# One-hots, sums and loads in the two tails of a graph kernel dealt anew among VectorE, ScalarE and GpSimd

## The diff under test

In both tails VectorE adds each bank from PSUM to `acc` itself, two steps behind the one-hot that it has just made. ScalarE copies nothing; it makes the second one-hot of the steps 0, 1 and 2 of each set, as 1 - (r - c)^2 with the negative part cut off (r the row's number, c the column's), in two activations: square, then positive part. VectorE makes the first one-hot of each step and the second one of step 3. GpSimd adds nothing; it issues the loads that ScalarE's queue issued.

```diff
-        moved = {1: work[:, 0:8 * Q * R].rearrange("p (k q r) -> p k q r", q=Q, r=R),
-                 3: work[:, 3072:3072 + 8 * Q * R].rearrange("p (k q r) -> p k q r", q=Q, r=R)}
+        squares = {k: work[:, o:o + 3 * WIN // 2].bitcast(BF16).rearrange("p (n c) -> p n c", n=3) for k, o in ((1, 0), (3, 3072))}
...
-            def late_adds(p):
-
-                with pool.Fori(EARLY // 2, SETS // 2) as i:
+            def late_loads(p):
+
+                all_stored(pool, p)
+
+                def turn(i):
                     for v in range(2):
-                        for n in range(4):
-                            add(pool, nc.gpsimd, p, 8 * i + 4 * v + n, "moved", moved[p["k"]][:, 4 * v + n])
-            late_adds(ph[0])
+                        for n in (1, 3):
+                            pool.wait_ge(p["mm"], 8 * i + 4 * v + n - 7)
+                            load_step(pool, p, 8 * i + 4 * v + n, n, v, "steprow_late")
+                with pool.Fori(EARLY // 2, SETS // 2 - 1) as i:
+                    turn(i)
+                pool.wait_ge(S["fix_store"], 16)
+                turn(SETS // 2 - 1)
+            late_loads(ph[0])
...
-            def late_moves(p):
-
-                all_stored(act, p)
-                cols = R if p is ph[0] else D
-                for v in range(2):
-                    for n in (1, 3):
-                        act.wait_ge(p["mm"], 4 * (EARLY + v) + n - 7)
-                        load_step(act, p, 4 * (EARLY + v) + n, n, v)
+            def late_onehots(p):
+
                 if p is ph[0]:
                     act.wait_ge(S["tr"], CHUNKS)
-                    act.wait_ge(S["mex_ready"], CHUNKS)
                 else:
                     for u in range(4):
                         act.wait_ge(s_x1st[u], 16 * uses(u, 4))
                     for u in range(4):
                         act.wait_ge(s_hsst[u], 16 * uses(u, 4))
-
-                def two_sets(i, last):
-                    for v in range(2):
-                        for n in range(4):
-                            k = 8 * i + 4 * v + n
-                            act.wait_ge(p["mm"], k + 1)
-                            act.wait_ge(p["added"], k - 7)
-                            nc.scalar.activation(moved[p["k"]][:, 4 * v + n, :, 0:cols], uslot(n, v, True)[:, :, 0:cols], ACT.Copy).then_inc(p["moved"], 1)
-                            if n % 2 and not last:
-                                load_step(act, p, k + 8, n, v)
-                with act.Fori(EARLY // 2, FIX_TURN) as i:
-                    two_sets(i, False)
+                t = squares[p["k"]]
+
+                def one_set(s):
+                    if not (isinstance(s, int) and s == EARLY):
+                        act.wait_ge(p["built_act"], 3 * s - 3 * EARLY)
+                    for n in range(3):
+                        last = nc.scalar.activation(t[:, n, :], node_of16[:, :], ACT.Square, scale=-1.0, bias=at(rel[:, 1, :], 4 * s + n))
+                    last.then_inc(p["squared"], 1)
+                    act.wait_ge(p["squared"], s - EARLY + 1)
+                    for n in range(3):
+                        act.wait_ge(p["mm"], 4 * s + n - 3)
+                        nc.scalar.activation(onehot[:, n, 1, :], t[:, n, :], ACT.Relu, scale=-1.0, bias=1.0).then_inc(p["built_act"], 1)
+
+                one_set(EARLY)
+                with act.Fori(EARLY + 1, 2 * FIX_TURN + 1) as s:
+                    one_set(s)
                 if p is ph[0]:
                     act.wait_ge(S["fix_q"], 1)
                     nc.scalar.activation(fixs[:, 9:11], fixs[:, 7:9], ACT.Exp).then_inc(S["fix_a"], 1)
-                with act.Fori(FIX_TURN, SETS // 2 - 2) as i:
-                    two_sets(i, False)
-                act.wait_ge(S["fix_store"], 16)
-                two_sets(SETS // 2 - 2, False)
-                two_sets(SETS // 2 - 1, True)
-            late_moves(ph[0])
+                with act.Fori(2 * FIX_TURN + 1, SETS) as s:
+                    one_set(s)
+            late_onehots(ph[0])
...
-            def late_sets(p, first_set, last_set):
-
-                with dve.Fori(first_set, last_set) as s:
-                    for n in range(4):
-                        dve.wait_ge(p["mm"], 4 * s + n - 3)
-                        for t in range(2):
-                            last = V.tensor_scalar(onehot[:, n, t, :], node_of16[:, :], at(rel[:, t, :], 4 * s + n), None, ALU.is_equal)
-                        last.then_inc(p["built"], 1)
+            def late_set(p, s, v, skip=0):
+
+                for n in range(4):
+                    k = 4 * s + n
+                    dve.wait_ge(p["mm"], k - 3)
+                    for t in range(2 if n == 3 else 1):
+                        last = V.tensor_scalar(onehot[:, n, t, :], node_of16[:, :], at(rel[:, t, :], k), None, ALU.is_equal)
+                    last.then_inc(p["built"], 1)
+                    if n >= skip:
+                        add(dve, V, p, k - 2, "mm", uslot((n + 2) % 4, v if n > 1 else 1 - v, True))
+
+            def late_turns(p, first_turn, last_turn):
+
+                with dve.Fori(first_turn, last_turn) as i:
+                    late_set(p, 2 * i, 0)
+                    late_set(p, 2 * i + 1, 1)
+
+            def last_adds(p):
+                for k in (STEPS - 2, STEPS - 1):
+                    add(dve, V, p, k, "mm", uslot(k % 4, 1, True))
...
-            late_sets(ph[0], EARLY, 2 * FIX_TURN + 1)
+            late_set(ph[0], EARLY, 0, skip=2)
+            late_set(ph[0], EARLY + 1, 1)
+            late_turns(ph[0], EARLY // 2 + 1, FIX_TURN)
+            late_set(ph[0], 2 * FIX_TURN, 0)
             fix_weights()
-            late_sets(ph[0], 2 * FIX_TURN + 1, 2 * FIX_TURN + 3)
+            late_set(ph[0], 2 * FIX_TURN + 1, 1)
+            late_set(ph[0], 2 * FIX_TURN + 2, 0)
             fix_parts()
-            late_sets(ph[0], 2 * FIX_TURN + 3, SETS)
+            late_set(ph[0], 2 * FIX_TURN + 3, 1)
+            late_turns(ph[0], FIX_TURN + 2, SETS // 2)
+            last_adds(ph[0])
...
-                    pe.wait_ge(p["steprow"][4 * v + n], 16 * (i + 1))
+                    if alone and n % 2:
+                        pe.wait_ge(p["steprow_late"][4 * v + n], 16 * (i + 1 - EARLY // 2))
+                    else:
+                        pe.wait_ge(p["steprow"][4 * v + n], 16 * (i + 1))
                     pe.wait_ge(p["built"], k + 1)
-                    if alone and not (isinstance(s, int) and s < EARLY + 2):
-                        pe.wait_ge(p["moved"], k - 7 - 4 * EARLY)
-                    elif alone and s == EARLY + 1:
+                    if alone and n < 3:
+                        pe.wait_ge(p["built_act"], 3 * s + n + 1 - 3 * EARLY)
+                    if alone and isinstance(s, int) and s == EARLY:
+                        pe.wait_ge(p["rows_ready"], CHUNKS)
+                    elif alone:
                         pe.wait_ge(p["added"], k - 7)
-                    elif alone:
-                        pe.wait_ge(p["rows_ready"], CHUNKS)
                     elif not (isinstance(s, int) and s == 0):
```

More of the change, by code:

```diff
@@ L247, in gnn_kernel @@
         S = {n: sem("s_" + n) for n in names}
-        ph = [{n: sem(f"s_{n}_{p}") for n in "rows_ready hi mid_in mid parts_ready built mm moved added".split()} for p in (1, 3)]
+        ph = [{n: sem(f"s_{n}_{p}") for n in "rows_ready hi mid_in mid parts_ready built built_act squared mm added".split()} for p in (1, 3)]
         for p, k in zip(ph, (1, 3)):
@@ L253, in gnn_kernel @@
             p["steprow"] = [sem(f"s_steprow{u}_{k}") for u in range(8)]
+            p["steprow_late"] = [sem(f"s_steprow_late{u}_{k}") if u % 2 else None for u in range(8)]
         s_gath = [sem(f"s_gath{u}") for u in range(4)]
@@ L303, in add @@
         def add(eng, instr, p, k, ready, sums):
-            eng.wait_ge(p[ready], k + 1 - (4 * EARLY if ready == "moved" else 0))
+            eng.wait_ge(p[ready], k + 1)
             w = eng.value_load(at(wtab[0:1, :], k), min_val=0, max_val=NW - 1)
@@ L311, in add, with load_step @@
             instr.tensor_tensor(a, a, sums[:, :, 0:cols], ALU.add).then_inc(p["added"], 1)
-        def load_step(eng, p, k, n, v):
+        def load_step(eng, p, k, n, v, loaded="steprow"):
             if isinstance(k, int) and k == STEPS - 1:
@@ L320, in load_step @@
             eng.dma_start(steprow[:, 4 * v + n, :, :, :].rearrange("p t s r -> p (t s r)"),
-                          rows_d[bass.ds(j * P, P), :]).then_inc(p["steprow"][4 * v + n], 16)
+                          rows_d[bass.ds(j * P, P), :]).then_inc(p[loaded][4 * v + n], 16)
         def load_set(eng, p):
@@ L569, in _ @@
             staged(pool, (0, gather3, 4))
-            late_adds(ph[1])
+            late_loads(ph[1])
             def with_x1(b, u, i):
@@ L764, in _ @@
             staged(act, (2, middle_part(ph[1], rows3, parts3), 2), (1, weight_rows, 4))
-            late_moves(ph[1])
+            late_onehots(ph[1])
```

(9 more changed lines are left out.)

## What the kernel has to compute

```python
# layer 0: softmax over the edges of each node, feature by feature
m = node_feats[src] + edge_feats
seg_max = segment_max(m, dst)            # 0 where a node has no edge
ex = exp(m - seg_max[dst])
a = ex / max(segment_sum(ex, dst)[dst], 1e-38)
x0 = relu(segment_sum(m * a, dst) @ W.T + b) + node_feats
x = layernorm(x + x0)
# layer 1: a graph convolution with self loops (src, dst, ew extended by them)
deg = segment_sum(ew, dst)
dinv = rsqrt(deg)                        # 0 where deg is 0
h = x @ W1.T
out = segment_sum(h[src] * (dinv[src] * ew * dinv[dst])[:, None], dst) + bias
x = layernorm(x + where(out > 0, out, prelu_w * out))
```

## Where the time went without the edit

| | before |
|---|---|
| time, median of 3 | 1702.97 us |
| time of the profiled execution | 1696.62 us |
| its span | 1694.8 us |
| busy PE / VectorE / ScalarE / GpSimd | 62% / 75% / 53% / 73% |
| 1420 to 1440 us: busy PE, VectorE, ScalarE, GpSimd of 20 us | 18.52, 20.00, 7.95, 15.72 us |
| granted clock there | 1.00 |

### Its profile

How to read it: one execution, slowest core, us unless ns; L and a number is a source line. 1 busy time by engine, 2 the same in 40 slices (tenths; PEclk the granted TensorE clock), 3 DMA queues, 4 the chain that set the end, 5 groups by cost and what they waited for, 6 DMA issues and landing times.

```text
span 1694.8 us, 57801 instructions
## 1 busy us (share of the span) xinstructions
PE 1047.8 (62%) x16281; PEld 857.6 (51%) x16281; DVE 1270.4 (75%) x3956; ACT 900.9 (53%) x2772; POOL 1238.8 (73%) x1246
## 2 busy tenths in 40 slices
PE   2547777777678788955540444555544449967775
PEld 2335666666567687844430444454444448852221
DVE  3558999999998999979981455555555549958998
ACT  1586666666666633368872233333333332349885
POOL 5767777777777337877777777777777755769986
PEclk9778889887987899989995676666676669989998
DMA  2235555554455443357762444444444444424543
GB/s 78 44 86 118 125 125 123 124 124 119 115 120 119 106 122 95 92 176 254 259 223 64 101 104 105 105 105 110 104 102 104 107 97 113 104 75 140 164 152 126
DMA packets 277396, 204.69 MB, mean 121 GB/s; under 512 B 93636, under 2 KB 245627, under 8 KB 277308
## 3 DMA queue, kind: packets, MB, share of 16 engines
q1 hardware_dynamic: 235760, 166.76, 34.5%
q0 software_dynamic: 25184, 25.74, 8.9%
q10 hardware_dynamic: 16364, 11.12, 2.5%
HBM read 125.39 MB, written 77.73 MB: 120 GB/s over the span
## 4 chain that ended last, share of the span: by engine, by line
POOL 31%; DVE 24%; issue 23%; PE 6%; DMA 5%; ACT 4%; DVEq 4%; POOLq 2%; ACTq 1%; SPq 0%
POOL work L567 22%; POOL acc L311 6%; DVE work L1109 3%; DVE work L1065 3%; POOL work L517 3%; DVEq L306 3%; DVE work L987 2%; PE bank L1188 2%; DVE onehot L931 2%; DVE work L1114 2%; DVE work L1070 2%; DVE work L1124 2%; DMA acc<-in_dst 1%; DVE work L988 1%; DVE work L998 1%
## 5 line engine op out<-in xcount | busy, mean ns | idle before, releaser
L1188 PE MATMUL bank<-steprow,onehot 128*128 128x65 bf16 (+1 forms) x14208 | 582.0, 207 | 320.3 <-DVE onehot L931 297.1
L1188 PEld LDWEIGHTS bank<-steprow,onehot 128*128 128x128 bf16 x14208 | 553.9, 107 | 348.6 <-DVE acc L311 189.7
L517 POOL DMA_INDIRECT work<-in_x,idx_now x360 | 393.5, 1093 | 119.8 <-issue 101.8
L567 POOL DMA_INDIRECT work<-hs_dram,idx_now x392 | 379.3, 968 | 123.7 <-issue 119.2
L759 ACT ACTIVATE work<-work,ewe 128x64 f32<-128x64 f32 x392 | 98.9, 335 | 310.3 <-DMA work<-hs_dram,idx_now 310.3
L311 POOL TENSOR_TENSOR acc<-acc,work 128x260 f32 (+1 forms) x208 | 169.0, 813 | 118.9 <-ACT work L698 84.6
L931 DVE TENSOR_SCALAR onehot<-node_of,rel 128x512 bf16<-128x512 bf16 x768 | 254.3, 373 | 0.0
L959 DVE TENSOR_TENSOR work<-work 128x520 f32<-128x520 f32 x98 | 67.6, 690 | 228.9 <-ACT work L635 228.8
L311 DVE TENSOR_TENSOR acc<-acc,bank 128x260 f32 (+1 forms) x384 | 161.0, 419 | 61.5 <-issue 51.9
L952 DVE TENSOR_SCALAR onehot<-node_of,rel 128x512 bf16<-128x512 bf16 x416 | 199.6, 557 | 1.5 <-PE bank L1188 0.9
L698 ACT ACTIVATE work<-bank 128x260 f32<-128x260 f32 (+1 forms) x208 | 77.9, 386 | 156.5 <-PE bank L1188 118.9
(11 more groups left out here) (204 smaller groups left out, 1870.7 us busy)
## 6 DMA issues: line engine op xcount, KB each, us to landing
steprow<-rows_dram SPq DMA_DIRECT2D x488, 97.5 KB
rows_dram<-work SPq DMA_DIRECT2D x98, 390.0 KB, 3.7
x_dram<-work SPq DMA_DIRECT2D x49, 256.0 KB, 2.9
hs_dram<-work SPq DMA_DIRECT2D x49, 256.0 KB, 3.1
work<-x_dram SPq DMA_DIRECT2D x49, 256.0 KB, 2.8
work<-in_ef SPq DMA_DIRECT2D x97, 128.0 KB
work<-in_x SPq DMA_DIRECT2D x48, 256.0 KB, 2.9
out<-work SPq DMA_DIRECT2D x48, 256.0 KB, 2.9
```

The lines of the kernel that those rows point to most:

```text
L517: nc.gpsimd.indirect_dma_start(g1[u][:, o:o + D], None, x[:, :], bass.IndirectOffsetOnAxis(ap=table[:, n0 + n:n0 + n + 1], axis=0)).then_i ...
L567: nc.gpsimd.indirect_dma_start(g3[u][:, n * D:(n + 1) * D], None, hs_d[:, :], bass.IndirectOffsetOnAxis(ap=idx_now[u][:, n:n + 1], axis=0) ...
L1188: last = T.matmul(u[:, q, 0:cols], onehot[:, n, t, q * P:(q + 1) * P], steprow[:, 4 * v + n, t, part, 0:cols], start=(t == 0 and part == 0 ...
```

## Measured

Run time went up by 1.0%.

The changed kernel takes 1719.40 us, the median of 4 runs (1713.21 to 1722.37), beside 1701.21 us for the kernel before (4 runs, 1697.44 to 1703.69): ratio 1.0101, 95% interval 1.0077 to 1.0126. It is slower by 18 us, about 1%, which is clear of what the runs scatter.

A forecast was written before the change was run, and what follows sets the result against it. VectorE and, a little more, GpSimd were taken to bound both tails; 26 sets at 3.5 us, 91 us, plus 2 and 1 make 94 us a tail, 33 us less in all: 1670 us, between 1656 and 1688.

The forecast's parts named there:

- VectorE and GpSimd bound the tails before: Both tails before the change: VectorE one-hots without a gap, 0.48 us each; GpSimd adds, 0.82 us plus waits, a little more binding.
- A set costs VectorE at most 3.4 us, since an add and two one-hots went round in 0.86 us: Both tails after the change: VectorE's adds and one-hots for four steps, at most 3.4 us, from 0.86 us with GpSimd idle.
- ScalarE needs 3.4 to 3.6 us a set: Both tails: six 512-wide activations at an estimated 0.53 us, 3.2 us, plus two waits for its own results.
- TensorE wants 3.1 to 3.3 us, and handoffs bring a set to 3.5 us: Both tails: TensorE's need for four steps; three engines nearly level, near 3.5 us with handoffs, 26 sets 91 us.
- Loads from GpSimd stay hidden: Both tails: two of four loads now issued by GpSimd keep eight slots of lead and should cost no time.
- Two us at the start, one at the end: Each tail: 2 us until the first square-made one-hot and 1 us for the last adds, added to the sets' 91 us.
- the forecast gain of 33 us: Both tails together: each was to fall from 110.4 to 94 us, 16.5 us less, 33 us in all.
- The named way to the slow side: Both tails: late GpSimd loads, or 0.635 us activations plus waits; 4.4 us a set, tail 117 us, kernel 1716 us; slower 0.03.

## Review

### Why the prediction was wrong

The main cause: in the loops of both tails VectorE's instruction stream, not the engine, sets the pace. Moving the add to VectorE moved with it the read of the window number from its table, 0.30 us, and the register arithmetic on it. From add to add the stream took 1.01 us, 1.13 us with two one-hots and 1.17 us at the start of a set, 4.32 us for four steps (1.01 + 1.01 + 1.13 + 1.17), and 0.28 us more for each second set, where a loop turn ends; so a set came to 4.46 us; it had been 3.88 us before (1734 matmuls in 70 us). With the read, and the arithmetic on it, left out of the looped sets the kernel took 1685.6 us, 34 us less than the changed kernel; with the read made twice 1837.5 us in the one run made of it, 118 us more, 0.67 us for each read; with VectorE's part written out without a loop, the work the same, 1690.5 us. Either relief alone brought a set back to 3.88 us.

- *VectorE and GpSimd bound the tails before.* Right. VectorE made one-hots without a gap, and GpSimd's adds, 1.0 us apart, ended about 4 and 7 us after ScalarE's last copies. That backlog is gone, and the one-hot went from 0.48 to 0.33 us. The Trainium skill ("SBUF — State Buffer", section "SBUF: two separate sides") says that VectorE, in its two-port performance modes, and GpSimd take a shared pair of ports by an exclusive lock; by that rule one-hots should stretch beside GpSimd's adds and not beside ScalarE's work, and the trace agrees: in the kernel before, seven one-hots in a row ahead of GpSimd's first add took 0.28 us each, and beside its adds they took 0.48 us.
- *A set costs VectorE at most 3.4 us, since an add and two one-hots went round in 0.86 us.* This step failed. The 0.86 us was read at 612 us, in the turns ahead of the tail that are written out behind their loop, with constant step numbers. There the stream has less to do between two adds and stays hidden. Most of each tail is a loop, 20 of 26 sets in the first and 24 in the second, and there an add with only one one-hot takes 1.01 us from add to add. A row from a written-out stretch was carried over to a looped one. The trace of the kernel before showed the difference: in the looped early sets at 1340 us the same add and two one-hots went round in 1.22 and 1.31 us, with VectorE idle ahead of the adds. The Trainium skill ("Perfetto Trace Analysis", section "DVE / Act Engine Instruction (TENSOR_ADD, Activation, etc)") draws the sequencer as pushing an instruction into a queue and then taking the next, so that the stream can run ahead of the engine. The trace agrees for the written-out turns, and in the loop it shows where that ends: when the stream itself is longer than the work.
- *ScalarE needs 3.4 to 3.6 us a set.* Too low, but not the cause. The estimate of 0.53 us for each activation back to back held for the positive parts (0.52 us from start to start, 1.67 us for three) and not for the squares (0.62 us, 1.95 us for three), and with both handoffs a set was 3.88 us where ScalarE led. Without its squares the changed kernel stayed at 1721.5 us.
- *TensorE wants 3.1 to 3.3 us, and handoffs bring a set to 3.5 us.* The four steps did run in 3.18 us when nothing held them. But no run had a set below 3.70 us: even written out and without squares, add, one-hot and product follow one another in part. The handoff was mis-sized, and this is the second step that failed: with VectorE's stream relieved a set took 3.88 us, no less than before the change, so even then the kernel took 1690.5 and 1685.6 us and not 1670.
- *Loads from GpSimd stay hidden.* Right. TensorE waited for no load from 1423 to 1530 us, and an issue took 0.54 us of GpSimd (536 to 646 ns over 104). The Trainium skill ("SBUF — State Buffer", section "SBUF: two separate sides", the box on DMAs issued from GpSimd) warns that GpSimd can't write descriptors while VectorE holds the shared ports; issues that vary by 0.11 us at most don't show it here.
- *Two us at the start, one at the end.* The start did not show in the first tail: ScalarE made its first positive parts from 613.1 us and TensorE's first product came at 617.1. The end was about right, 1.3 us for two adds after the last product. Left out of the sum altogether was the correction in the first tail, where TensorE loses 7.2 us now and lost 3.7 before.

In the sum, by estimate from these figures: the stream, 44 looped sets at 4.46 us in place of 3.88, is 26 us; the handoffs, 52 sets at 3.88 us in place of 3.5, are 20 us (the eight sets outside the loops were not measured by themselves); the correction, for which the forecast had no term, is 7 us. These 53 us turn the forecast gain of 33 us into a loss of 20; measured was a loss of 18. What the new division did gain, 10 and 14 us once the stream was relieved, came mostly from the ends of the tails and not from shorter sets: from the last gather to the first use of the sums the second layer took 133.8 us before and 122.5 us with VectorE's part written out.

The first tail's stretch lost 9.7 us more than the second's. The correction is 3.5 us of it, GpSimd's backlog, about 7 us in the second tail against 4, is 3, and the last one-hot ahead of the second tail started 2.7 us sooner after the last gather (18.1 against 20.8 us), for which no run was made. That the second tail has four looped sets more goes the other way by 2 us; the rest is open.

The named way to the slow side (late loads, or activations of 0.635 us with waits on top, 4.4 us a set) had the size of the set almost right and the engine wrong: what made a set long was VectorE's stream.

### What to carry to other kernels

When an operation moves to another engine, move its register reads, address arithmetic and waits with it in the sum: an add of 0.42 us brought about 0.6 us of instruction stream along, and that was free only as long as the engine's own work for the step was longer. Read the price of a step from a row of the same form of code; a turn written out with constants and the same turn in a loop differed here by 0.2 us a step. If the chain of waits is made of the engine's queue, cut reads or write the loop out before dealing out work again: the same division of work was 1% slower than the kernel before with the loop and 0.5% faster without.

### What the hardware showed that I had not expected

A read of one number from SBUF into a register costs VectorE's stream 0.30 us, with the arithmetic and gaps behind it 0.63 us by the trace and 0.67 us by the time. Two 512-wide positive parts back to back start 0.52 us apart (1.15 us for two, 0.63 us for one), but squares whose bias is a column in SBUF picked by the step start 0.62 us apart (1.95 us for three, 0.71 us for one). That the column is picked by a loop's register is not the reason: the first set's squares, whose step numbers are constants, took 1.93 us for three. The two differ in more than the bias, and no run told what it is.
